# The second mixture of experts: logits of three batches computed in the last attention step, earlier last norms, sums begun from X in PSUM, and fetches one expert further ahead

## What was changed

- In step 19 TensorE turns the tokens of batches 0, 1 and 2 and multiplies them by the router (slots 3 to 14), in the PSUM bank that the maxima leave idle; ScalarE copies the turned tokens and VectorE takes the logits there. The turning of the biases moves to slot 0 of step 19. Only batch 3 is left for the second mixture.
- In steps 18 and 19 the output projection, residual and norm of the step before are placed five slots sooner.
- The two PSUM banks of the sums are begun with X, multiplied by the identity in f32, instead of with a product of zeros in bf16. It is issued behind the last logits and ahead of the rounds. The last norms read the sums from PSUM, so VectorE no longer adds X at the end; all four batches' moments come ahead of the four applications.
- Eight small copies of VectorE move from behind the softmax's subtraction to ahead of the last logits.
- Token numbers are fetched one expert further ahead; VectorE takes them between the gating of an expert's rows and the rest of that work.
- The output is stored in four parts, one a batch, instead of two.

Lines of context are left out of the diff where they say nothing.

```diff
@@ -243,7 +243,6 @@
...
         vals = gt_space[:, 256:416].bitcast(BF16).rearrange("p (e t v) -> p e t v", e=E1, t=NT)
-        no_rows = gt_space[:, 416:416 + P // 2].bitcast(BF16)
         picks = eq_space[:, 0:64].bitcast(BF16).rearrange("p (t c e) -> p t c e", t=NT, c=2)
@@ -322,6 +321,7 @@
...
+        l_read, l_read_before = f_read, B
         m1_loaded, l_done, l_exp_in, l_exp, try_ready, try_counted = map(s_, (
@@ -372,6 +372,17 @@
...
+        LAST_STEP = NSTEP - 1
+        TURN_BIAS, TURN_TOKENS, LOGITS, TAKE_LOGITS = 0, (3, 7, 12), (5, 9, 14), (6, 10, 15)
+        NO_PREP = range(NSTEP - 2, NSTEP)
+        SOONER = {TURN_NORMED: 4, PROJ_OUT: 6, ADD_RESIDUAL: 6, TAKE_VAR: 7, APPLY_NORM: 8}
+        def norm_slot(stage, i):
+            return SOONER[stage] if i in NO_PREP else stage
+        ROUTED_INSIDE = len(TURN_TOKENS)
@@ -429,6 +440,10 @@
...
+        def token_bank(b):
+            return psM[:, m_at["o", LAST_STEP, 1] % 3, :] if b < ROUTED_INSIDE else ps[:, 7, :]
@@ -638,11 +653,10 @@
...
                 load_expert1(e)
-            for c in range(2):
-                sp.wait_ge(final_ready, 2 * (c + 1))
-                sp.dma_start(out[2 * c:2 * c + 2].rearrange("b (t p) d -> p (b t) d", p=P), X[:, 4 * c:4 * c + 4, :])\
-                    .then_inc(out_stored, 16)
-            sp.wait_ge(out_stored, 32)
+            for b in range(B):
+                sp.wait_ge(final_ready, b + 1)
+                sp.dma_start(out[b].rearrange("(t p) d -> p t d", p=P), X[:, QB * b:QB * (b + 1), :]).then_inc(out_stored, 16)
+            sp.wait_ge(out_stored, 16 * B)
@@ -770,6 +784,8 @@
...
                 pe.wait_ge(oT_ready, 2 * n + half + 1)
+                if (n, half) == (LAST_STEP, 1):
+                    pe.wait_ge(l_read, l_read_before + ROUTED_INSIDE)
                 if at >= 3:
@@ -778,6 +794,35 @@
...
+            def turn_tokens(b):
+                pe.wait_ge(x_ready, NSTEP - B + b + 1)
+                if b == 0:
+                    pe.wait_ge(setup_act, 1)
+                elif b < ROUTED_INSIDE:
+                    pe.wait_ge(l_read, l_read_before + b)
+                else:
+                    pe.wait_ge(wo_read, NSTEP)
+                for t in range(QB):
+                    mm = pe.transpose(token_bank(b)[:, t * P:(t + 1) * P], X[:, QB * b + t, :], ident[:, :])
+                mm.then_inc(xa_turned, 1)
+            def token_logits(b):
+                if b == 0:
+                    pe.wait_ge(m1_loaded, 64)
+                pe.wait_ge(xa_ready, B + b + 1)
+                for t in range(QB):
+                    at = QB * b + t
+                    mm = pe.matmul(token_bank(b)[:, S + t * E1:S + (t + 1) * E1], xT_all[:, at * P:(at + 1) * P], router[:, :],
+                                   start=True, stop=True)
+                mm.then_inc(l_done, 1)
+            def turn_bias():
+                pe.wait_ge(m1_loaded, 64)
+                pe.wait_ge(m_used, m_at["s", LAST_STEP, 15] + 1)
+                pe.transpose(token_bank(0)[:, 0:E1 * NF], b1_rows[:, :], ident[0:E1 * NF, 0:E1 * NF]).then_inc(setup_pe, 1)
@@ -979,12 +1024,11 @@
...
             def second_mixture():
-                pe.wait_ge(m1_loaded, 64)
-                pe.wait_ge(wo_read, NSTEP)
-                pe.transpose(psX[:, 0, 0:E1 * NF], b1_rows[:, :], ident[0:E1 * NF, 0:E1 * NF]).then_inc(setup_pe, 1)
-                pe.wait_ge(setup_act, 1)
-                score_tokens(lambda b: (x_ready, NSTEP - B + b + 1), B, router[:, :],
-                             lambda t: psX[:, 0, t * E1:(t + 1) * E1]).then_inc(l_done, 1)
+                turn_tokens(B - 1)
+                token_logits(B - 1)
+                for c in range(2):
+                    pe.matmul(psM[:, c, :], ident[:, :], X[:, 4 * c:4 * c + 4, :].rearrange("p t d -> p (t d)"),
+                              start=True, stop=False, skip_group_check=True)
                 for n in range(TRIES):
@@ -1006,18 +1050,15 @@
...
-                def start_sums():
+                def add_biases():
                     pe.wait_ge(wT_ready, 1)
-                    for c in range(2):
-                        pe.matmul(psM[:, c, :], no_rows[:, :], passed[:, :, :, :].rearrange("p t c e -> p (t c e)"),
-                                  start=True, stop=False, skip_group_check=True)
                     for t in range(NT):
...
                     pe.wait_ge(x_fetched[e], fetched_before + 16 * SB)
-                    pe.wait_ge(tokens_ready, min(e + 2, E1))
+                    pe.wait_ge(tokens_ready, min(e + 3, E1))
                     if e >= 1:
@@ -1052,8 +1093,8 @@
...
                         pe.wait_ge(tokens_ready, e)
-                    if e >= 2:
-                        pe.wait_ge(xs_ready, e - 1)
+                    if e >= 3:
+                        pe.wait_ge(xs_ready, e - 2)
                     for t in range(NT):
@@ -1082,10 +1123,13 @@
...
                         down(r - 1)
-                    if r + 3 < E1:
-                        fetch(r + 3)
+                    if r == -3:
+                        fetch(0)
+                        fetch(1)
+                    elif r + 4 < E1:
+                        fetch(r + 4)
                     if r == -2:
-                        start_sums()
+                        add_biases()
                     if 0 <= r - 2:
@@ -1117,12 +1161,19 @@
...
                                 ff_down(ff)
-                        if j == TURN_NORMED and tail:
+                        if j == norm_slot(TURN_NORMED, i) and tail:
                             turn_normed(i - 1)
-                        if j == PROJ_OUT and tail:
+                        if j == norm_slot(PROJ_OUT, i) and tail:
                             project_out(i - 1)
...
                             turn_outputs(i, 0)
+                        if i == LAST_STEP:
+                            if j in TURN_TOKENS:
+                                turn_tokens(TURN_TOKENS.index(j))
+                            if j in LOGITS:
+                                token_logits(LOGITS.index(j))
+                            if j == TURN_BIAS:
+                                turn_bias()
                         if j == max_slot(i, lo) and mid:
@@ -1225,15 +1276,19 @@
...
-            def copy_tokens(turned):
-                for b in range(B):
-                    act.wait_ge(xa_turned, turned + b + 1)
-                    act.activation(xT_all[:, b * S:(b + 1) * S], ps[:, 6, 0:S], ACT.Copy).then_inc(xa_ready, 1)
+            def copy_tokens(turned, b, src):
+                act.wait_ge(xa_turned, turned + b + 1)
+                act.activation(xT_all[:, b * S:(b + 1) * S], src, ACT.Copy).then_inc(xa_ready, 1)
+            def copy_bias():
+                act.wait_ge(setup_pe, 1)
+                act.activation(b1_cols[:, :], token_bank(0)[:, 0:E1 * NF], ACT.Copy).then_inc(setup_act, 1)
...
                 act.activation(centT[:, :], psX[:, 0, 0:G0 + E0], ACT.Copy).then_inc(centT_ready, 1)
-                copy_tokens(0)
+                for b in range(B):
+                    copy_tokens(0, b, ps[:, 6, 0:S])
@@ -1273,9 +1328,7 @@
...
             def second_mixture():
-                act.wait_ge(setup_pe, 1)
-                act.activation(b1_cols[:, :], psX[:, 0, 0:E1 * NF], ACT.Copy).then_inc(setup_act, 1)
-                copy_tokens(B)
+                copy_tokens(B, B - 1, token_bank(B - 1)[:, 0:S])
                 act.wait_ge(l_exp_in, 1)
@@ -1334,12 +1387,17 @@
...
                                 ff_relu(ff, FF_UP.index(j))
-                        if j == TURN_NORMED and tail:
+                        if j == norm_slot(TURN_NORMED, i) and tail:
                             copy_normed(i - 1)
...
                             copy_outputs(i, 0)
+                        if i == LAST_STEP:
+                            if j in TURN_TOKENS:
+                                copy_tokens(B, TURN_TOKENS.index(j), token_bank(0)[:, 0:S])
+                            if j == TURN_BIAS:
+                                copy_bias()
                         if j == max_slot(i, lo) and mid:
@@ -1766,20 +1824,26 @@
...
+            def take_logits(b):
+                if b == 0:
+                    dve.wait_ge(m1_loaded, 64)
+                dve.wait_ge(l_done, b + 1)
+                dve.tensor_tensor(G[:, QB * b:QB * (b + 1), :], token_bank(b)[:, S:S + QB * E1].rearrange("p (t e) -> p t e", t=QB),
+                                  router_bias[:, :].rearrange("p (o e) -> p o e", o=1).broadcast_to([P, QB, E1]),
+                                  ALU.add).then_inc(l_read, 1)
             def second_mixture():
-                dve.wait_ge(m1_loaded, 64)
-                dve.wait_ge(l_done, 1)
-                one = lambda v: v.rearrange("p (t o) -> p t o", o=1).broadcast_to([P, NT, E1])
-                every = lambda v: v.rearrange("p (o e) -> p o e", o=1).broadcast_to([P, NT, E1])
```

(54 more changed lines are left out.)

## The computation

```python
# L1 cross attention, then the second mixture; every sum is followed by a layer norm
x = _layernorm(x + _L1_xattn_ref(x, ctx_1024, ctx_1024, mask, Wq, bq, ...))

xf = x.reshape(-1, h)                               # 1024 tokens x 128
logits = xf @ router_w + router_b                   # 8 experts
scores = jax.nn.softmax(logits, axis=-1)
G, idx = jax.lax.top_k(scores.T, 256)               # each expert takes 256 tokens
toks = xf[idx]
h1 = jax.nn.relu(jnp.einsum('ekh,ehf->ekf', toks, w1) + b1[:, None, :])
eo = jnp.einsum('ekf,efh->ekh', h1, w2) + b2[:, None, :]
contrib = (eo * G[..., None]).reshape(-1, h)
y = jnp.zeros_like(xf).at[idx.reshape(-1)].add(contrib)
x = _layernorm(x + y.reshape(b, s, h))              # the output
```

## Where the time went without the edit

| | |
|---|---|
| time, median of 3 (lowest to highest) | 741.07 us (738.08 to 742.5) |
| profiled execution: time, span | 739.45 us, 737.7 us |
| busy share of the span: TensorE, VectorE, ScalarE, GpSimd | 80%, 67%, 45%, 27% |
| mean granted TensorE clock, share of full speed | 0.892 |
| steps 18 and 19 | about 576 to 607 us |
| finish of step 19's output | about 607 to 614 us |
| logits of the second mixture | 614 to 623.5 us |
| softmax, ten rounds, places | 623.5 to 656 us |
| expert loop | 656 to 722.7 us |
| last norms and store | 722.7 to 737.7 us |

### Its profile

One profiled execution on the slowest core, in us unless ns is written; L12 is line 12 of the kernel. 1 busy time (PEld: TensorE's weight loads), 2 busy tenths in 40 slices (PEclk: granted clock), 3 DMA queues, 4 the chain that ended last, 5 costly groups with the idle time before them and its releaser, 6 DMA issues.

```text
span 737.7 us, 15131 instructions
## 1 busy us (share of the span) xinstructions
PE 590.9 (80%) x5392; PEld 412.9 (56%) x5392; DVE 496.7 (67%) x1751; ACT 328.4 (45%) x698; POOL 198.6 (27%) x249
## 2 busy tenths in 40 slices
PE   4789989999999876659997146899999995258992
PEld 1556655555555544549996023566555543137992
DVE  3757899998987657864424247777989942664444
ACT  2156656666776642204443013466656661004430
POOL 6111111112221234066640765211101010024411
PEclk9999999999999988959999557999999995557997
DMA  4545454423332361017861154333333021002300
GB/s 108 126 119 140 124 132 96 110 65 80 92 91 44 115 188 29 0 35 194 244 166 40 46 121 116 88 88 89 88 88 80 11 89 29 0 16 55 105 30 28
DMA packets 66988, 64.68 MB, mean 88 GB/s; under 512 B 8073, under 2 KB 60994, under 8 KB 64322
## 3 DMA queue, kind: packets, MB, share of 16 engines
q1 hardware_dynamic: 63986, 57.68, 30.0%
q0 software_dynamic: 2928, 6.04, 3.7%
HBM read 51.14 MB, written 12.06 MB: 86 GB/s over the span
## 4 chain that ended last, share of the span: by engine, by line
PE 45%; DVE 22%; issue 11%; DMA 10%; POOL 5%; ACT 4%; SPq 2%; POOLq 0%; DVEq 0%; ACTq 0%
PE ps L745 6%; PE ps L766 5%; PE ps L723 5%; DVE ps L1410 4%; DMA slot_y_dram<-y_rows 4%; PE ps L752 3%; PE ps L958 3%; DMA stackK<-k_parts_dram 3%; PE ps L1070 2%; DMA stackQ<-mT 2%; POOL arena L2092 2%; PE ps L1044 2%; PE ps L972 2%; PE ps L1033 2%; PE ps L778 2%
## 5 line engine op out<-in xcount | busy, mean ns | idle before, releaser
L1182 ACT ACTIVATE arena<-ps 128x512 f32<-128x512 f32 (+1 forms) x320 | 173.3, 553 | 80.3 <-PE ps L752 67.7
L1414 DVE TENSOR_REDUCE mx<-ps 128x2 f32<-128x256 f32 (+1 forms) x192 | 109.7, 596 | 31.2 <-PE ps L729 25.3
L723 PE MATMUL ps<-stackK,stackQ 73*128 73x256 bf16 (+1 forms) x640 | 119.0, 272 | 13.7 <-DMA stackK<-k_parts_dram 9.9
L745 PE MATMUL ps<-stackQ,stackK 76*128 76x256 bf16 (+1 forms) x640 | 118.9, 268 | 7.1 <-DMA stackQ<-mT 7.1
L1410 DVE CUSTOM_DVE_ANT_0 ps<-ps,given 128x256 f32<-128x256 f32 x256 | 100.9, 450 | 4.2 <-PE ps L723 3.7
L766 PE MATMUL ps<-arena,v_aug 128*32 128x256 f32 (+1 forms) x1280 | 95.8, 373 | 1.9 <-ACT arena L1182 1.1
L723 PEld LDWEIGHTS ps<-stackK,stackQ 73*128 73x128 bf16 x640 | 63.7, 102 | 42.4 <-DMA stackK<-k_parts_dram 10.8
L745 PEld LDWEIGHTS ps<-stackQ,stackK 76*128 76x128 bf16 x640 | 50.5, 99 | 65.2 <-issue 26.6
L2066 POOL TENSOR_TENSOR rstd<-var_eps,neg_half 128x2 f32<-128x2 f32 x36 | 25.5, 707 | 199.7 <-DVE var_eps L1471 199.7
L2077 POOL DMA_INDIRECT slot_rows<-x_dram,tok x40 | 44.9, 1122 | 42.8 <-DVE tok L1682 32.5
L752 PE MATMUL ps<-givenT,ident_b 128*128 128x512 bf16 x128 | 49.2, 384 | 0.0
(11 more groups left out here) (299 smaller groups left out, 1116.2 us busy)
## 6 DMA issues: line engine op xcount, KB each, us to landing
stackQ<-q_parts_dram SPq DMA_DIRECT2D x54, 192.0 KB
stackK<-k_parts_dram SPq DMA_DIRECT2D x18, 576.0 KB
q_parts_dram<-q_parts SPq DMA_DIRECT2D x60, 64.0 KB
k_parts_dram<-k_parts SPq DMA_DIRECT2D x20, 192.0 KB, 2.1
slot_y_dram<-y_rows SPq DMA_DIRECT2D x32, 80.0 KB
wg_b<-in_L_ffn_wg SPq DMA_DIRECT2D x8, 256.0 KB, 3.7
wu_b<-in_L_ffn_wu SPq DMA_DIRECT2D x8, 256.0 KB, 4.4
wd_b<-in_L_ffn_wd SPq DMA_DIRECT2D x8, 256.0 KB, 5.0
```

The lines of the kernel that those rows point to most:

```text
L723: mm = pe.matmul(psM[:, at % 3, j * S:j * S + kw], stackQ[0:KEY_ROWS, buf, h, qb * P:(qb + 1) * P], stackK[0:KEY_ROWS, buf, h, 0:kw], star ...
L745: mm = pe.matmul(psE[:, at % 3, i * S + q0:(i + 1) * S], stackK[:, buf, h, kb * P:(kb + 1) * P], stackQ[0:ALL_ROWS, buf, h, q0:S], start=n ...
L1182: act.activation(probsT[:, unit % 3, i:i + 2, q0:S], psE[:, at % 3, :].rearrange("p (h q) -> p h q", h=2)[:, :, q0:S], ACT.Exp, scale=SCAL ...
L1414: mm = dve.tensor_reduce(mx[:, qb, h:h + 2], psM[:, at % 3, :].rearrange("p (h k) -> p h k", h=2)[:, :, 0:kw], AX, ALU.max, negate=True)
```

## Forecast, written ahead of the run

From step 20 on the kernel was taken as one chain of short dependent pieces, so what leaves it counts almost in full: -2.3 - 0.9 - 2.1 = -5.3 us, so 735.8 us, between 731.5 and 739.5.

## Measured

The kernel now needs 1.0% less time.

The kernel after the change takes 734.66 us (median; 730.24 to 738.91) beside 740.87 us (737.89 to 742.5) for the kernel before: a ratio of 0.990, with a 95% interval of 0.988 to 0.993. The medians are 6.2 us apart (a quotient of 0.992); the ratio is an estimate of its own from all executions and stands for 7.3 us, with 5.3 to 9.2 us in its interval. The forecast was 735.8 us, in a range from 731.5 to 739.5. A second set of executions gave 0.991 (0.987 to 0.995). Executions of one kernel lie up to 8.7 us apart, and in their traces the granted clock of TensorE falls and rises at other places; the profiled execution of the kernel after took 738.91 us, the slowest of its set, and its span of 737.2 us stands beside 737.7 us before. So the two traces are compared by stretches between the same instructions, not by their spans.

A forecast was written before the change was run, and what follows sets the result against it.

The forecast's parts named there:

- The logits leave the chain: Last residual to last logits: only batch 3 stays, its norm exposed (2.4 us), logits 2.0 us; they end 4.5 us sooner.
- What step 19 pays for it: Step 19, TensorE full: three batches' turning and logits at 0.75 us each cost 2.2 us; net with the logits -2.3 us.
- the way to the other side: Steps 18 and 19 stall about 5 us, clock rises later in the expert loop: 743 us; slower overall given 0.06.
- Softmax and X products: Behind the logits: copies off the chain give 0.5 us, two f32 products with X lose 0.5 us; net 0.
- Expert loop: At 675.33 TensorE waits 1.82 us for token numbers; taken first, about 0.9 us goes; steady loop stays.
- Norms: End, 722.67 to 730.67: without the sums with X and with all moments first, about 1.8 us goes.
- stores: End of the kernel: the smaller last store gives 0.3 us.
- an earlier rise: TensorE's clock rising earlier would add to the gain; no size given.

## Looking back

### Why the prediction was right in its total, and where two of its steps were off

The change makes the kernel 6 to 7 us faster (ratios of 0.990 and 0.991 in two sets of executions; 734.66 beside 740.87 us in the first), and 5.3 us were forecast. The largest cause that the traces show is the end of the kernel: with X already in the PSUM sums, all moments ahead of the applications and four stores instead of two, the time from the last addition to the end falls by 2.9 us (1.8 us by the dropped additions and the order of the norms, 1.1 us behind the last application). Put alone into the kernel before, this part measured a ratio of 0.995 (0.992 to 0.998), the only part that was faster beyond its interval. The fetches one expert ahead are worth 1.0 to 1.3 us, and 0.997 (0.994 to 1.000) alone. Moving three batches' logits is worth nothing by the stretches: 58.1 us from the last values projection to the last logits with it and 58.15 us without, 0.998 (0.995 to 1.001) alone. The three ratios multiply to 0.990, but each of them is known only within 0.003.

**The logits leave the chain: right.** The forecast said that the stretch from the last residual to the last logits would shrink by 4.5 us although the last batch's own norm comes onto the chain. It shrank from 9.39 to 5.08 us, by 4.3 us, although the norm stood there with 2.4 us, as forecast.

**What step 19 pays for it: the step that failed.** The forecast gave 2.2 us for turning and multiplying three batches in step 19, from TensorE's own time alone, and so a net gain of 2.3 us. Steps 18 and 19 grew by 0.8 + 3.5 = 4.3 us, and nothing was left. Between two traces in which it runs wholly at full clock step 19 grew by 4.0 us (18.77 to 22.74 us), so that at equal clock the move cost about 0.5 us more than it gave. Two things were wrong. TensorE's own work was mis-sized: its busy time in step 19 rose by 3.2 us at full clock (16.00 to 19.25 us): about 1 us for each batch and not 0.75 us, and 0.2 us for the biases. And its waits were put at nothing: TensorE's idle time grew by 0.7 us in step 19 and by 1.2 us in step 18.

In step 19 TensorE stood 1.0 us before turning batch 1, because VectorE took batch 0's logits behind a residual that waits for TensorE. With the logits taken ahead of the residual that wait was gone, and step 19 was 1.2 us shorter up to the point where the clock falls. In step 18 the sooner norms are the only thing that the change touches. VectorE is busy there 28 of 30 us; the norm's application now stands ahead of maxima that TensorE waits for, 1.3 us long (kernel after):

```profile
591.54 0.99 DVE L1584 TENSOR_SCALAR X<-res,mv,rstd 128x128 f32<-128x128 f32 x2
...
593.46 0.63 PE L794 MATMUL ps<-ident,arena 128*128 128x128 f32 x4 [1.32 <-DVE mx L1468]
```

In the kernel before, TensorE's only wait in that stretch is this one (us in total, times, longest):

```profile
PE ps L813 <- DVE m_parts L1446: 0.2, 1, 0.2
```

Such stalls had been named as the way to the other side, with 5 us; they came, with about 2 us.

**Softmax and X products: right.** Forecast was a net of zero, 0.5 us won by the copies and 0.5 us lost by the products. The first count of the rounds came 3.41 us behind the last logits, 3.34 us before, and 2.81 us with the copies moved and the products left out: 0.5 us won, 0.6 us lost. The products took 3.61 us at half clock (3.4 us forecast).

**Expert loop: right, and slightly undersized.** TensorE's wait for the token numbers, between the first matrices of two experts, fell from 1.82 to 0.91 us, as forecast; with smaller gains around it the stretch gave 1.0 to 1.3 us where 0.9 us had been said. The steady loop, TensorE busy 41.03 of 41.16 us at full clock, stayed but for the 0.7 us of VectorE's addition, which only stood at its end, and 0.2 us.

**Norms right, stores mis-sized.** Norms without the additions were to give 1.8 us and gave 0.7 + 1.1 = 1.8 us. The smaller last store was to give 0.3 us; the end behind the last application fell from 7.03 to 5.91 us, and it did so in every kernel with four stores (5.86 to 5.91) and in none with two (6.99 to 7.03). The last store moves 128 KB instead of 256 KB. Cut where the last packets end, two stores first, then four:

```profile
730.67:732.65 1.98, 0.00 (x0) 0.00 (x0) 0.00 (x1) 0.00 (x0) 0.00 (x0) 0.50 0.44 132
732.65:737.70 5.05, 0.00 (x0) 0.00 (x0) 0.00 (x0) 0.00 (x0) 0.00 (x0) 0.50 0.00 0
...
731.29:732.80 1.51, 0.00 (x0) 0.00 (x0) 0.00 (x0) 0.00 (x0) 0.00 (x0) 0.57 0.70 199
732.80:737.20 4.40, 0.00 (x0) 0.00 (x0) 0.00 (x0) 0.00 (x0) 0.00 (x0) 0.50 0.00 0
```

The packets end 0.5 us sooner, which is the part that the forecast had in mind; another 0.6 us lies behind the last packet, in a stretch where no engine is busy and no packet moves, and the forecast had nothing for it. The Trainium skill (DMA: Bandwidth & Descriptors, Anatomy of one DMA) gives a DMA by GpSimd's path about 2 us fixed and then its bytes at 436 GB/s, so by it the halved store would be worth 0.3 us, an estimate. This trace's 1.1 us is more. What shortens the stretch behind the last packet was not tried.

**What no stretch explains, and the clock.** The stretches sum to -4.4 us in one pair of traces and to -5.3 us in the other. The times say -6.2 us by the medians and -7.3 us by the ratio, whose interval begins at -5.3 us. The 1 to 3 us between them are not assigned to anything by these runs. A candidate is the moment at which the granted clock rises from 1.2 to 2.4 GHz in the expert loop: identical loop code took 23.5 us with the rise 12 us behind the first fetch and 26 us with the rise at 18 us. In four traces of kernels with the logits moved it rose 11.9, 12.4, 13.3 and 17.8 us behind the first fetch, in four without 15.1, 17.9, 17.9 and 18.5 us. The forecast named an earlier rise only as something that would add to the gain. Whether the change makes the early rise more frequent stays open: eight traces are few, and the higher mean clock (0.8966 beside 0.8885) follows in part from work that left a stretch at half clock. The Trainium skill (TensorE: Matmul & The Clock Gate, What's actually happening) says that "the default state is throttled, and activity releases the throttle", and that what watches the activity is free-running, so that the moment of a transition differs from run to run. The traces agree that it differs: behind the X products, 3.61 us of unbroken work at 1.2 GHz, the clock was up (0.98) for 3.5 us in the second trace of the kernel after and stayed at 0.50 in the first.

So the total came out right by errors that cancel, and that is luck: 2.3 us too much for the logits, against 0.8 us too little for the stores, 0.3 to 0.6 us for the loop, and 1 to 3 us of gain that the stretches do not hold.

### What to carry to other kernels

Work moved off a chain into a step where an engine is full is paid for there, and not only with that engine's own time: ask also in which order the other engines take what it makes. Here 4.3 us left the chain, and steps 18 and 19 took 4.3 us more; 2.2 us had been forecast from durations alone, and 1.9 us of idle time, in two waits for VectorE above all, came on top of busy time that was itself larger than forecast. What paid was work dropped outright at the very end, where nothing overlaps it. And where one execution differs from the next by 1%, compare two traces stretch by stretch between the same instructions, and look at the granted clock of the stretch before giving a difference to the code: a wait of 1.0 us that was taken away seemed worth 0.5 us until step 19 was cut where the clock fell.

### What the runs showed of the hardware

- The same loop, instruction for instruction, took 25.85 and 26.15 us at a mean granted clock of 0.65 and 23.48 us at 0.75, in three executions with the same code there. Executions of one kernel, unchanged, lay between 730 and 739 us.
- Two f32 products of 512 columns in a stretch that is idle otherwise kept TensorE busy for 3.61 us at 1.2 GHz and were followed by 3.5 us at 2.4 GHz in one execution of the same kernel and by none in another. In the kernel with the logits taken ahead of the residual the clock rose for 3.3 us too, beginning in the last of the products; with the products, the last norms and the four stores in the kernel before it stayed down.
- With four stores of 128 KB instead of two of 256 KB the program ended 5.9 us and not 7.0 us behind the last instruction of VectorE. Its last packets ended 1.5 us and not 2.0 us behind that instruction, and the program ended 4.4 us and not 5.0 us behind them, in four traces each.
